# FP4 rounding by adding and subtracting a multiple of the value's power of two

### Which function is being tuned?

```python
_GRID = jnp.array([0.0, 0.5, 1.0, 1.5, 2.0, 3.0, 4.0, 6.0])
_MID = jnp.array([0.25, 0.75, 1.25, 1.75, 2.5, 3.5, 5.0])

def fp4_quant_dequant(x):            # blocks of 16 along the last dim
    xb = x.reshape(shape[:-1] + (shape[-1] // BLOCK, BLOCK))
    scale = jnp.max(jnp.abs(xb), axis=-1, keepdims=True) / 6.0
    scale = jnp.maximum(scale, jnp.float32(1e-12))
    xn = xb / scale
    idx = jnp.searchsorted(_MID, jnp.abs(xn))
    q = _GRID[idx] * jnp.sign(xn) * scale
    return q.reshape(shape)

def fp4_linear(x, w):
    return jnp.einsum('bsk,nk->bsn', fp4_quant_dequant(x), fp4_quant_dequant(w))

gate, y = fp4_linear(x, w_gate), fp4_linear(x, w_up)   # x: 4 x 1024 x 128, weights 352 x 128
return fp4_linear(silu(gate) * y, w_down)              # hidden: 4 x 1024 x 352
```

### What does the change do?

Absolute value, sign and the comparisons with seven middle points are dropped. The scaled value's exponent bits are masked out, which leaves its power of two; this is raised to at least 1 and multiplied by 1.5 * 2^22, and the product is added to the scaled value and subtracted again, so that the float32 addition rounds to the grid. The inverse scale is first multiplied by 1 - 2^-23. ScalarE no longer takes part in quantizing. Semaphores of that exchange are gone, and the buffers size, sign, low and high give way to binade, lifted and level.

```diff
@@ -34,6 +34,7 @@
 BANK = 512
 KSPLIT = 9 * HD
 KBIAS = 12
+EXPONENT, LIFT, TOWARDS_ZERO = 0x7F800000, 1.5 * 2.0 ** 22, 1.0 - 2.0 ** -23
@@ -340,42 +341,28 @@
         self.k, self.nc = k, k.nc
         n = widest // FP4_BLOCK
         self.scale, self.inverse = k.sb("scale", [P, n]), k.sb("inverse", [P, n])
-        self.scaled, self.size = k.sb("scaled", [P, widest]), k.sb("size", [P, widest])
-        self.sign = k.sb("sign", [P, widest], BF16)
-        self.low, self.high = k.sb("low", [P, widest], BF16), k.sb("high", [P, widest], BF16)
-
-    def scale_down(self, link, src, width, scaled_ready):
+        self.scaled, self.binade, self.lifted = k.sb("scaled", [P, widest]), k.sb("binade", [P, widest]), k.sb("lifted", [P, widest])
+        self.level = k.sb("level", [P, widest], BF16)
+
+    def quantize(self, link, dst, src, width):
+
+
         v, n = self.nc.vector, width // FP4_BLOCK
         blocks = lambda ap: ap.rearrange("p (n c) -> p n c", c=FP4_BLOCK)
-        link(v.tensor_reduce(self.scale[:, 0:n], blocks(src), AX.X, ALU.max, apply_absolute_value=True))
-        link(v.tensor_scalar(self.scale[:, 0:n], self.scale[:, 0:n], 1.0 / 6.0, 1e-12, ALU.mult, ALU.max))
-        link(v.reciprocal(self.inverse[:, 0:n], self.scale[:, 0:n]))
-        v.tensor_tensor(blocks(self.scaled[:, 0:width]), blocks(src), along(self.inverse[:, 0:n], FP4_BLOCK),
-                        ALU.mult).then_inc(scaled_ready, 1)
-
-    def split(self, width, split_ready):
-
-        self.nc.scalar.activation(self.size[:, 0:width], self.scaled[:, 0:width], ACT.Abs).then_inc(split_ready, 1)
-        self.nc.scalar.activation(self.sign[:, 0:width], self.scaled[:, 0:width], ACT.Sign).then_inc(split_ready, 1)
-
-    def round(self, link, dst, width, split_ready, b):
-
-
-        v, n = self.nc.vector, width // FP4_BLOCK
-        size, low, high = self.size[:, 0:width], self.low[:, 0:width], self.high[:, 0:width]
-        link.eng.wait_ge(split_ready, 2 * b + 1)
-        link(v.tensor_scalar(high, size, 5.0, 2.0, ALU.is_gt, ALU.mult))
-        link(v.scalar_tensor_tensor(high, size, 3.5, high, ALU.is_gt, ALU.add))
-        link(v.tensor_scalar(low, size, 0.25, None, ALU.is_gt))
-        link(v.scalar_tensor_tensor(high, size, 2.5, high, ALU.is_gt, ALU.add))
-        link(v.scalar_tensor_tensor(low, high, 2.0, low, ALU.mult, ALU.add))
-        for middle_point in (0.75, 1.25, 1.75):
-            link(v.scalar_tensor_tensor(low, size, middle_point, low, ALU.is_gt, ALU.add))
-        link.eng.wait_ge(split_ready, 2 * b + 2)
-        link(v.scalar_tensor_tensor(low, low, 0.5, self.sign[:, 0:width], ALU.mult, ALU.mult))
-        blocks = lambda ap: ap.rearrange("p (n c) -> p n c", c=FP4_BLOCK)
-        return v.tensor_tensor(blocks(dst), blocks(low), along(self.scale[:, 0:n], FP4_BLOCK), ALU.mult)
+        scale, inverse = self.scale[:, 0:n], self.inverse[:, 0:n]
+        scaled, binade, lifted, level = (t[:, 0:width] for t in (self.scaled, self.binade, self.lifted, self.level))
+        link(v.tensor_reduce(scale, blocks(src), AX.X, ALU.max, apply_absolute_value=True))
+        link(v.tensor_scalar(scale, scale, 1.0 / 6.0, 1e-12, ALU.mult, ALU.max))
+        link(v.reciprocal(inverse, scale))
+        link(v.tensor_scalar(inverse, inverse, TOWARDS_ZERO, None, ALU.mult))
+        link(v.tensor_tensor(blocks(scaled), blocks(src), along(inverse, FP4_BLOCK), ALU.mult))
+        bits = lambda ap: ap.bitcast(mybir.dt.int32)
+        link(v.tensor_scalar(bits(binade), bits(scaled), EXPONENT, None, ALU.bitwise_and))
+        link(v.tensor_scalar(binade, binade, 1.0, LIFT, ALU.max, ALU.mult))
+        link(v.tensor_tensor(lifted, scaled, binade, ALU.add))
+        link(v.tensor_tensor(level, lifted, binade, ALU.subtract))
+        return v.tensor_tensor(blocks(dst), blocks(level), along(scale, FP4_BLOCK), ALU.mult)
...
@@ -410,13 +397,10 @@
         def _(dve):
             link = Chain(dve, chain)
             dve.wait_ge(loaded, 16 * 7)
-            fp4.scale_down(link, raw[:], width, scaled_ready)
-            fp4.round(link, quantized[:], width, split_ready, 0).then_inc(quantized_ready, 1)
+            fp4.quantize(link, quantized[:], raw[:], width).then_inc(quantized_ready, 1)
 
         @block.scalar
         def _(act):
-            act.wait_ge(scaled_ready, 1)
-            fp4.split(width, split_ready)
...
@@ -474,8 +457,7 @@
-                fp4.scale_down(link, xn[:], J * D, xscaled)
-                fp4.round(link, xq[:], J * D, xsplit, b).then_inc(xq_ready, 1)
+                fp4.quantize(link, xq[:], xn[:], J * D).then_inc(xq_ready, 1)
...
@@ -485,8 +467,7 @@
-                fp4.scale_down(link, hidden[:], J * FF4, hscaled)
-                fp4.round(link, hq[:], J * FF4, hsplit, b).then_inc(hq_ready, 1)
+                fp4.quantize(link, hq[:], hidden[:], J * FF4).then_inc(hq_ready, 1)
...
@@ -500,8 +481,6 @@
-                act.wait_ge(xscaled, b + 1)
-                fp4.split(J * D, xsplit)
...
@@ -516,8 +495,6 @@
-                act.wait_ge(hscaled, b + 1)
-                fp4.split(J * FF4, hsplit)
```

More of the change, by code:

```diff
@@ L390, in fp4_weights @@
     cleared, loaded, chain = k.sem("cleared"), k.sem("loaded"), k.sem("chain")
-    scaled_ready, split_ready, quantized_ready = k.sem("scaled_ready"), k.sem("split_ready"), k.sem("quantized_ready")
+    quantized_ready = k.sem("quantized_ready")
     in_psum, copied = k.sem("in_psum"), k.sem("copied")
@@ L451, in fp4_ffn @@
     chain = k.sem("chain")
-    xscaled, xsplit, xq_ready = k.sem("xscaled"), k.sem("xsplit"), k.sem("xq_ready")
-    hscaled, hsplit, hq_ready = k.sem("hscaled"), k.sem("hsplit"), k.sem("hq_ready")
+    xq_ready, hq_ready = k.sem("xq_ready"), k.sem("hq_ready")
     gate_in_psum, gate_ready, hidden_ready = k.sem("gate_in_psum"), k.sem("gate_ready"), k.sem("hidden_ready")
```

### What did one profiled run look like?

How to read it: one execution, slowest core, us unless ns; L and a number is a source line. 1 busy time by engine, 2 the same in 40 slices (tenths; PEclk the granted TensorE clock), 3 DMA queues, 4 the chain that set the end, 5 groups by cost and what they waited for, 6 DMA issues and landing times. The chain is left out here.

```text
span 5010.8 us, 56218 instructions
## 1 busy us (share of the span) xinstructions
PE 3079.3 (61%) x15053; PEld 1563.1 (31%) x15053; DVE 3393.2 (68%) x7605; ACT 2330.2 (47%) x5582; POOL 1565.8 (31%) x3722
## 2 busy tenths in 40 slices
PE   3523366666633243566666666666766938999869
PEld 1322222222222132233333333343343223444322
DVE  4677687978977766677777777777762256666522
ACT  1112143433422112777777877777761212555622
POOL 0000043734620000666666666566650000000000
PEclk8666688888876665666666666666665566999965
DMA  1000000000000001000000000000000022222000
GB/s 42 0 0 0 13 0 0 0 0 0 0 0 0 0 23 29 15 15 15 16 17 14 17 17 14 16 15 17 15 5 22 2 66 34 30 33 36 11 2 17
DMA packets 61249, 71.16 MB, mean 14 GB/s; under 512 B 30378, under 2 KB 33708, under 8 KB 60652
## 3 DMA queue, kind: packets, MB, share of 16 engines
q1 hardware_dynamic: 60880, 67.32, 6.2%
HBM read 52.05 MB, written 14.68 MB: 13 GB/s over the span
## 5 line engine op out<-in xcount | busy, mean ns | idle before, releaser
L1933 ACT ACTIVATE unused<-score,point 128x256 uint8<-128x256 f32 (+7 forms) x1152 | 680.6, 593 | 24.0 <-POOL point L1658 23.7
L1944 ACT ACTIVATE pT<-banks 128x512 f32<-128x512 f32 (+3 forms) x768 | 364.9, 477 | 365.0 <-PE banks L1739 364.5
L127 POOL TENSOR_TENSOR rstd<-vare,minus_half 128x8 f32<-128x8 f32 x38 | 62.3, 1639 | 1411.1 <-DVE vare L119 1411.1
L737 POOL TENSOR_TENSOR gain<-du,b_now 128x1024 f32<-128x1024 f32 x128 | 413.1, 3247 | 214.8 <-DVE state L790 133.6
L889 PE MATMUL banks<-seen,ident 128*128 128x512 f32 x512 | 304.3, 726 | 214.3 <-DVE seen L796 214.3
L1802 DVE TENSOR_SCALAR_CACHE_REDUCE score<-banks 128x256 f32<-128x256 f32 (+3 forms) x992 | 424.9, 450 | 16.0 <-PE banks L1709 15.2
L1670 POOL TENSOR_TENSOR below<-score,pen 128x256 f32<-128x256 f32 (+7 forms) x512 | 421.0, 845 | 36.9 <-DVE pen L1832 25.0
L790 DVE TENSOR_TENSOR_SCAN state<-decay,gain 128x1024 f32<-128x1024 f32 x128 | 407.0, 3218 | 24.5 <-POOL gain L737 12.0
L1422 DVE TENSOR_REDUCE best<-banks 128x1 f32<-128x512 f32 (+3 forms) x512 | 289.5, 587 | 192.3 <-PE banks L1327 95.8
L1443 ACT ACTIVATE pT<-banks 128x256 f32<-128x256 f32 (+7 forms) x512 | 325.1, 651 | 194.6 <-PE banks L1352 118.4
L1736 PE MATMUL banks<-qh,kh 86*128 86x512 bf16 (+3 forms) x768 | 323.9, 423 | 141.4 <-ACT rows L1953 102.5
(11 more groups left out here) (327 smaller groups left out, 6930.3 us busy)
## 6 DMA issues: line engine op xcount, KB each, us to landing
qh<-q_parts SPq DMA_DIRECT2D x576, 16.0 KB
kh<-k_parts SPq DMA_DIRECT2D x576, 16.0 KB
qh<-q_parts SPq DMA_DIRECT2D x144, 64.0 KB
kh<-k_parts SPq DMA_DIRECT2D x144, 64.0 KB
q_parts<-qs SPq DMA_DIRECT2D x8, 768.0 KB, 3.8
k_parts<-ks SPq DMA_DIRECT2D x4, 768.0 KB, 3.7
pair_sums<-sums_now SPq DMA_DIRECT2D x64, 36.0 KB, 1.5
sums<-pair_sums SPq DMA_DIRECT2D x1, 2304.0 KB, 9.6
```

The source lines that it names most:

```text
L737: nc.gpsimd.tensor_tensor(gain[:, c, :], du[:, c, :], b_now[:, slot, :], ALU.mult).then_inc(gain_ready, 1)
L1933: last = nc.scalar.activation(unused[:, at], score[i % BUFFERS][:, at], ACT.Sign, bias=bias[:, r:r + 1], accum_out=signs[:, i % CLASSES, r ...
L1944: nc.scalar.activation(pT[:, pT_at[u]:pT_at[u] + q1 - q0], slot(t)[:, 0:q1 - q0], ACT.Exp, scale=1.0 / SHRINK).then_inc(tile_read, 1)
```

### How long did it take before?

| | us |
|---|---|
| median of 3 runs | 5018.09 |
| lowest and highest of them | 5012.36, 5028.45 |
| the profiled execution, its own time | 5012.55 |
| its span, first to last instruction | 5010.8 |
| VectorE busy over the span | 3393.2 (68%) |
| TensorE busy over the span | 3079.3 (61%) |
| ScalarE busy over the span | 2330.2 (47%) |

### What happened to the run time?

The edit saved 4.1% of the run time.

| | before | after |
|---|---|---|
| median, us | 5016.38 (4 runs, 5012.36 to 5028.45) | 4810.48 (4 runs, 4804.89 to 4813.71) |
| ratio, 95% interval | | 0.9585 [0.9565, 0.9604] |
| span of the profiled execution, us | 5010.8 | 4811.6 |
| VectorE busy, us | 3393.2 | 3218.8 |
| ScalarE busy, us | 2330.2 | 2275.0 |

The kernel is 205.9 us faster, 4.1%. VectorE is busy 174.4 us less, so some of the gain was idle time of VectorE.

A forecast was written before the change was run, and what follows sets the result against it. VectorE's chain was taken to bound the two FP4 stages. Eight batches at 25.3 us (18.0 hidden layer, 7.3 x) gave 202 us, the weights 7.6 us, 210 us in all: 4809 us predicted, range 4790 to 4830.

The forecast's parts named there:

- What sets the time in the FP4 stages: Two FP4 stages: VectorE sets the time; shortening its chain gains up to TensorE's idle time, 39.84 and 14.01 us.
- What goes and what comes: Chain from scaling to last multiplication: nine operations and a wait go, five come; 27.8 to 9.8 us (hidden layer), 11.5 to 4.2 (x).
- five operations that come: New rounding on VectorE: mask, maximum with lift, addition, subtraction, and the short multiplication of the inverse.
- The mask at the quick rate: Mask on integer bits: assumed at one-source rate, 1.63 us for 2816 columns; otherwise 16 us more in all, 4825 us.
- The wait for ScalarE: VectorE's chain: wait for ScalarE's absolute value counted among what goes; ScalarE's freed time worth nothing beyond it.
- The full gain of x: Quantizing x: chain 7.3 us shorter per batch, below TensorE's 14.01 us idle, so 6.7 us of slack remains.
- The sum: Both FP4 stages: 8 x 25.3 = 202 us, plus some 7.6 us for the weights, 210 us in all.
- a few us may come on top: TensorE in the FP4 stages: if it runs quicker after shorter pauses, a few us of extra gain.
- The strongest rival: Integer mask so slow it eats everything, above 26 us for a batch's two passes; about 5040 us; chance of slower 0.01.

### Why was the prediction right?

The main cause of the outcome is that VectorE's chain of dependent operations between scaling and quantized value became shorter, in two stages where TensorE waits for the end of that chain twice in each batch. With five two-source operations added to the new rounding, and nothing else changed, the kernel took 4996.7 us, 186.2 us over the 4810.5 us of the changed kernel. The smaller cause is the wait for ScalarE inside the chain, which is gone: put back alone, it cost 27.4 us. Up to the end of the second FP4 stage, which is called the FP4 part here, the two came to 185.0 and 29.2 us, where 213.2 us had been gained.

- **What sets the time in the FP4 stages.** The forecast took VectorE as the limit there, as TensorE had been idle 39.84 and 14.01 us when the quantized data came. This holds: after the change TensorE is still idle for 21.92 and 6.93 us at the same places. The forecast had 6.7 us for the second. It does not mean that VectorE is always busy there: from one quantized hidden layer to the next it works for 40.7 of 54.5 us, and for most of the rest it waits for the products and the Silu that make the hidden layer.
- **What goes and what comes.** A chain of 27.8 us for the hidden layer and 11.5 us for x was to become 9.8 and 4.2 us. Measured, with the extra multiplication of the inverse, are 9.9 and 4.2 us. The forecast spoke of five operations that come; four of them lie in this stretch, and the fifth, the short multiplication of the inverse, ahead of the scaling. All have the lengths of their neighbours of the same form.
- **The mask at the quick rate.** Whether a mask on integer bits runs at the rate of other operations with one tensor and constants was the main doubt, worth 16 us. The int32 mask took 1626 ns for 2816 columns, the float32 operation after it 1627 ns.
- **The wait for ScalarE.** It was counted inside the chain. Put back alone, the exchange made the kernel 27.4 us slower in the medians and 29.2 us in the FP4 part, against 31 us by the rows. ScalarE's busy time as such was worth nothing, as forecast: there the sign was computed as well, and nothing waited for it.
- **The full gain of x, although it runs beside the down projection.** With the old rounding for x alone the kernel took 4861.9 us, 51.4 us over the changed one (55.1 us in the FP4 part), and the time from one quantized hidden layer to the next was 7.2 us longer against the 7.3 us forecast.
- **The sum.** Forecast were 202 us from the eight batches and 7.6 us from the weights. The weights gave 7.8 us, and the FP4 part with them 213.2 us (212.3 us in a second pair of profiles). The forecast said that a few us may come on top if TensorE runs quicker after shorter pauses. This is what the traces show: from one quantized hidden layer to the next 25.6 us were gained, where the two chains account for 25.2 us. Before, this time was 79.7 or 79.9 us in three batches and 80.5 or 80.7 us in three others; TensorE's mean granted clock in the products with w_gate and w_up was 0.79 or 0.80 of full speed in the short ones and 0.73 or 0.74 in the long ones. After, it was 0.79 or 0.80 in all six.
- **What the forecast did not have.** It took the four layers behind the FP4 stages as unchanged. They were 14.0 us longer in the first pair of profiles and 6.6 us in the second. Some 6 us of this lie in one long stretch of attention, which took 1806.1 and 1806.0 us before and 1812.2 and 1812.0 us after, and lengths between these in the three other kernels; why stays open. The rest is within what a repetition moves. The medians give 205.9 us in all, some 7 us less than the FP4 part gained. That the forecast of 4809 us lies within 2 us of 4810.5 us is therefore luck in part: about 3 us too little for the FP4 part and nothing for the later part, and a median before that was 1.7 us lower with its fourth run, nearly cancelled.
- **The strongest rival.** A mask so slow that it eats the gain is ruled out by the 1626 ns. Its figures did not follow from the forecast's sum: with the 2.3 us that the mask of a batch was already counted at, it would have had to take about 28.5 us in a batch, not 26 us, to leave no gain, and 5040 us was not worked out.

### What carries over to other kernels?

When one engine runs a chain of dependent full-width operations and all others wait for its end, the gain of a shorter chain can be added up from rows: each operation by its kind and columns, plus each wait for another engine, up to the idle time that the waiting engine shows (that limit is argued, no kernel here came near it). Count a reduction or a reciprocal by its own row and not by its number of sources: here a reduction of 2816 columns took 3.09 us, and on 176 columns a reciprocal took 1.25 us and a multiplication by a constant 0.25 us. Handing two of a chain's operations to an idle engine isn't free if the chain waits for the first of them: here one such exchange cost 2.6 us for 2816 columns, while a maximum and a mask on VectorE itself cost 1.6 us each. Rounding to a floating-point grid needs no comparison with each middle point: a mask, a maximum with a multiplication, an addition and a subtraction do it here, in four operations. Their number does not depend on how many levels lie between two powers of two; that only sets the multiple, here 1.5 * 2^22 for a spacing of half the power of two.

### What did the runs show of the hardware?

- A bitwise operation with a constant on float32 data seen as int32 runs as quickly as a float32 one-source operation: 693 against 694 ns for 1024 columns, 1626 against 1627 ns for 2816. From the kernel after:

```profile
L362 DVE TENSOR_SCALAR binade<-binade 128x1024 f32<-128x1024 f32 x8 | 5.6, 694 | 0.3
L361 DVE TENSOR_SCALAR binade<-scaled 128x1024 int32<-128x1024 int32 x8 | 5.5, 693 | 0.3
```

- `scalar_tensor_tensor` with both tensors and its result in bfloat16 was no quicker than with one float32 tensor: the multiplication by the sign in the kernel before took 3092 ns for 2816 columns, a comparison with the float32 absolute value 3093 ns. The small types of the old rounding made none of VectorE's operations in it quicker.

```profile
L371 DVE SCALAR_TENSOR_TENSOR high<-size,high 128x2816 bf16<-128x2816 f32 x8 | 24.7, 3093 | 0.3
L376 DVE SCALAR_TENSOR_TENSOR low<-low,sign 128x2816 bf16<-128x2816 bf16 x8 | 24.7, 3092 | 0.8
```

- In the kernel before, the time from one quantized hidden layer to the next went long and short by 0.6 to 1.0 us with the same instructions; the mean granted clock of TensorE in the products with w_gate and w_up was 0.73 or 0.74 in the long ones and 0.79 or 0.80 in the short. The first two lines are a long and a short one; the third is a piece of the pause in which TensorE waits for the quantized hidden layer, and the fourth a piece of the work after it (the third figure from the end is TensorE's mean granted clock).

```profile
455.00:472.00 17.00, 14.96 (x40) 8.76 (x40) 4.99 (x10) 6.07 (x11) 0.00 (x0) 0.73 0.00 0
535.70:552.20 16.50, 14.06 (x40) 8.09 (x40) 5.36 (x10) 4.79 (x10) 0.00 (x0) 0.79 0.00 0
...
560.00:590.00 30.00, 0.00 (x0) 0.00 (x0) 27.09 (x10) 4.99 (x2) 0.00 (x0) 0.50 0.00 0
...
600.00:602.00 2.00, 2.00 (x19) 1.86 (x18) 0.00 (x0) 1.06 (x4) 0.00 (x0) 1.00 0.00 0
```

  In the pause the granted clock was 0.50 of full speed, the lower of its two levels (1.2 GHz), and ten microseconds into the work it was 1.00 (2.4 GHz). The Trainium skill (TensorE: Matmul & The Clock Gate, "HAM oscillation — how this bites in real kernels") describes a kernel whose idle gaps let the clock fall again and again. These rows agree in that the clock falls in the stage with the long pauses: its mean over the whole time from one quantized hidden layer to the next was 0.63 to 0.65 with pauses of 40 and 14 us, and 0.72 with pauses of 22 and 7 us.
